# Transposed probability tiles in more PSUM banks, waits without a carrier instruction, and cross exponentials one slot later

### Which function is being tuned?

```python
x = x + self_attention(layernorm(x), q_w, q_b, k_w, k_b, v_w, v_b, o_w, o_b)
x = x + causal_attention(q=layernorm(x), k=ctx, v=ctx)        # 16 heads
h = layernorm(x)
logits = h @ W_gate.T                                         # 8 experts
rw = softmax(top_2(logits))
x = x + relu(h @ W_up.T) @ W_down.T + sum(rw) * (h @ W_expert)
```

### What does the change do?

`plan()` now also chooses a bank for each transposed tile. Candidates are the two t banks, and each m bank that no filler uses from two slots before to three slots after the tile's slot; the one whose last use began longest ago is taken. The wait ahead of a transpose, and that ahead of a filler, is for whatever held that bank before. `wait_alone`, which put a wait on an extra semaphore instruction of the engine, is replaced by an ordinary wait, which the next instruction carries itself, at six places: the maxima, the normalization statistics, the gate, GpSimd's scaling and two small ones. And ScalarE executes exponential `k` of a cross-attention pair one slot later, after that slot's copy of a transposed tile; exponentials of self-attention pairs stay where they were, and where a self-attention pair follows a cross one, the outstanding exponential goes first.

```diff
--- before.py
+++ after.py
@@ -173,10 +173,39 @@
         bank_of[key] = 2
         running.setdefault(z, []).append((key, 0))
         ended.setdefault(z + 1, []).append(key)
-    return bank_of, before, running, ended
-
-
-BANK_OF, BEFORE, RUNNING, ENDED = plan()
+    spans = [sorted((z, z + slots + held, key) for z, slots, held, key in jobs if bank_of[key] == n) for n in range(2)]
+    users = {n: [(z, end, key) for z, end, key in spans[n]] for n in range(2)}
+    latest = {("t", n): None for n in range(NTB)}
+    stamp = {("t", n): -10 ** 6 + n for n in range(NTB)}
+    turn_bank, turn_before = {}, {}
+    for P in range(NP):
+        for i in range(PAIRS):
+            z = PAIRS * P + i
+            choice = [("t", n) for n in range(NTB)]
+            for n in range(2):
+                if z > PAIRS and all(end + 2 <= z or start >= z + 4 for start, end, key in users[n] if key[0] != "T"):
+                    choice.append(("m", n))
+            at = {c: max([start for start, end, key in users[c[1]] if start < z], default=-10 ** 6) if c[0] == "m" else stamp[c]
+                  for c in choice}
+            best = min(choice, key=lambda c: at[c])
+            turn_bank[P, i] = best
+            if best[0] == "t":
+                turn_before[P, i] = latest[best]
+                latest[best], stamp[best] = ("T", P, i), z
+            else:
+                users[best[1]].append((z, z + 1, ("T", P, i)))
+    for n in range(2):
+        prior = None
+        for start, end, key in sorted(users[n]):
+            if key[0] == "T":
+                turn_before[key[1:]] = prior
+            else:
+                before[key] = prior
+            prior = key
+    return bank_of, before, running, ended, turn_bank, turn_before
+
+
+BANK_OF, BEFORE, RUNNING, ENDED, TURN_BANK, TURN_BEFORE = plan()
 
 
 def decoder_block(nc, dram):
@@ -265,7 +294,6 @@
         v_loaded, y_stored = [sem("v_loaded0"), sem("v_loaded1")], sem("y_stored")
         kraw_in = [sem("kraw_in0"), sem("kraw_in1")]
         stack_in = [[sem(f"stack_in{i}{h}") for h in range(2)] for i in range(2)]
-        dve_passed, pool_passed = sem("dve_passed"), sem("pool_passed")
         ln_stat, ln_mv, ln_eps, ln_rstd, ln_done = (sem(n) for n in ("ln_stat", "ln_mv", "ln_eps", "ln_rstd", "ln_done"))
         lnt_mm, lnt_hi, lnt_lo = sem("lnt_mm"), sem("lnt_hi"), sem("lnt_lo")
         q_mm, q_hi, q_lo = sem("q_mm"), sem("q_hi"), sem("q_lo")
@@ -296,6 +324,8 @@
         def emptied(key):
 
             kind, n, m = key if len(key) == 3 else (*key, 0)
+            if kind == "T":
+                return copied(n, m)
             return {"L": (lnt_lo, KC * n + m + 1), "Q": (q_lo, SELF_AT[n] + 1 if kind == "Q" else 0), "K": (k_lo, n + 1), "V": (v_out, NT * n + m + 1),
                     "O": (o_out, NT * n + m + 1), "FL": (fl_lo, KC * n + m + 1),
                     "FG": (gate_out, n + 1), "FU": (h_lo_done, KC * n + m + 1), "FE": (exp_out, NT * n + m + 1),
@@ -305,7 +335,8 @@
             return s_bank[(PAIRS * P + i) % NS][:, 0:PART * (i % NT + 1)]
 
         def turned_tile(P, i):
-            return t_bank[(PAIRS * P + i) % NTB][:, 0:T - PART * (i % NT)]
+            kind, n = TURN_BANK[P, i]
+            return (t_bank if kind == "t" else m_bank)[n][:, 0:T - PART * (i % NT)]
 
         def out_bank(key):
             return [*m_bank, pv_bank][BANK_OF[key]]
@@ -426,8 +457,8 @@
                         pe.wait_ge(p_done, PAIRS * own_rank(P) + NT * (h + 1))
                     else:
                         pe.wait_ge(p_exp, PAIRS * P + NT * (h + 1))
-                if PAIRS * P + i >= NTB:
-                    pe.wait_ge(*(copied(P, i - NTB) if i >= NTB else copied(P - 1, PAIRS + i - NTB)))
+                if TURN_BEFORE[P, i] is not None:
+                    pe.wait_ge(*emptied(TURN_BEFORE[P, i]))
                 dst = turned_tile(P, i)
                 for qb in range(kb, NT):
                     mm = nc.tensor.transpose(dst[:, chunk(qb - kb)],
@@ -614,7 +645,7 @@
 
                 h, qb = divmod(i, NT)
                 N = PART * (qb + 1)
-                wait_alone(dve, s_mm, PAIRS * P + i + 1, dve_passed)
+                dve.wait_ge(s_mm, PAIRS * P + i + 1)
                 nc.vector.tensor_tensor_reduce(probs[:, (2 * P + h) % 3, OFF[qb]:OFF[qb + 1]], score_tile(P, i),
                                                mask[:, T - N:T], -SCALE, BIG, ALU.add, ALU.min,
                                                negmax[:, P % 2, h, qb:qb + 1]).then_inc(s_max, 1)
@@ -643,14 +674,14 @@
                     dve.wait_ge(x_loaded[t], 16 * (j + 1))
                 src = xt if j < B else RES[j - B]
                 nc.vector.bn_stats(stats[:, t, :], src[:, t, :]).then_inc(ln_stat, 1)
-                wait_alone(dve, ln_stat, NT * j + t + 1, dve_passed)
+                dve.wait_ge(ln_stat, NT * j + t + 1)
                 nc.vector.bn_aggr(mv[:, t, :], stats[:, t, :]).then_inc(ln_mv, 1)
 
             def f_stats_of(f, t):
                 if t == 0:
                     dve.wait_ge(c_out, KC * (f + 1))
                 nc.vector.bn_stats(f_stats[:, t, :], RES[f][:, t, :]).then_inc(f_stat, 1)
-                wait_alone(dve, f_stat, NT * f + t + 1, dve_passed)
+                dve.wait_ge(f_stat, NT * f + t + 1)
                 nc.vector.bn_aggr(f_mv[:, t, :], f_stats[:, t, :]).then_inc(f_mv_done, 1)
 
             def split_lo(i, c):
@@ -757,7 +788,7 @@
                                           out_bank(("FG", f))[:, :].rearrange("p (t e) -> p t e", t=NT)[:, :, 0:NE])\
                         .then_inc(gate_out, 1)
                 if u == TURN_AT + 2:
-                    wait_alone(dve, gate_out, f + 1, dve_passed)
+                    dve.wait_ge(gate_out, f + 1)
                     for t in range(NT):
                         nc.vector.max(top[:, t, :], logits[:, t, :]).then_inc(g_step, 1)
                     dve.wait_ge(g_step, done + NT)
@@ -921,10 +952,15 @@
                     for key in ENDED.get(z, ()):
                         if key[0] not in ("O", "FE", "FD"):
                             empty(key)
-                    if 0 <= s + 1 < NP:
+                    P, k = divmod(z - 1 + PAIRS, PAIRS)
+                    if other(P // 2) and own((s + 1) // 2):
+                        exped(P, k)
+                    if own((s + 1) // 2):
                         exped(s + 1, i)
                     if 0 <= s < NP and i in T_ACT:
                         turned(s, i)
+                    if other(P // 2) and not own((s + 1) // 2):
+                        exped(P, k)
                     if s % 2 == 0 and 0 <= s // 2 - 1 < NG and i == 2:
                         context_hi(s // 2 - 1)
                     if s % 2 == 1 and other((s + 3) // 2) and i == 3:
@@ -940,18 +976,18 @@
             def scaled(P, h, qb):
 
                 if qb == 0:
-                    wait_alone(pool, r_done, 2 * own_rank(P) + h + 1, pool_passed)
+                    pool.wait_ge(r_done, 2 * own_rank(P) + h + 1)
                 tile = probs[:, (2 * P + h) % 3, OFF[qb]:OFF[qb + 1]]
                 nc.gpsimd.tensor_scalar(tile, tile, rsum[:, P % 2, h, qb:qb + 1], 0.0, ALU.mult, ALU.add).then_inc(p_done, 1)
 
             def ln_scale(j):
-                wait_alone(pool, ln_mv, NT * (j + 1), pool_passed)
+                pool.wait_ge(ln_mv, NT * (j + 1))
                 nc.gpsimd.tensor_scalar(veps[:, :], mv[:, :, 1], EPS, None, ALU.add).then_inc(ln_eps, 1)
                 pool.wait_ge(ln_eps, j + 1)
                 nc.gpsimd.tensor_tensor(rstd[:, :], veps[:, :], neg_half[:, 0:NT], ALU.pow).then_inc(ln_rstd, 1)
 
             def f_scale(f):
-                wait_alone(pool, f_mv_done, NT * (f + 1), pool_passed)
+                pool.wait_ge(f_mv_done, NT * (f + 1))
                 nc.gpsimd.tensor_scalar(f_veps[:, :], f_mv[:, :, 1], EPS, None, ALU.add).then_inc(f_eps, 1)
                 pool.wait_ge(f_eps, f + 1)
                 nc.gpsimd.tensor_tensor(f_rstd[:, :], f_veps[:, :], neg_half[:, 0:NT], ALU.pow).then_inc(f_rstd_done, 1)
```

### What did one profiled run look like?

One profiled execution on the slowest core, in us unless ns is written; L12 is line 12 of the kernel. 1 busy time (PEld: TensorE's weight loads), 2 busy tenths in 40 slices (PEclk: granted clock), 3 DMA queues, 4 the chain that ended last, 5 costly groups with the idle time before them and its releaser, 6 DMA issues.

```text
span 765.4 us, 14496 instructions
## 1 busy us (share of the span) xinstructions
PE 696.5 (91%) x4480; PEld 530.6 (69%) x4480; DVE 505.9 (66%) x1726; ACT 514.4 (67%) x1450; POOL 256.3 (33%) x390
## 2 busy tenths in 40 slices
PE   4998999989998998988768977899988999899998
PEld 3875787767777776765545745677766777677786
DVE  5567676666767766666757677767886667764622
ACT  6578877667777777677868676876777776773110
POOL 2645544323554346523542365311221101001000
PEclk9999999999999999999989987999989999999999
DMA  9553433346332553438544594434353443510101
GB/s 317 143 146 84 120 68 75 85 117 186 76 78 65 171 152 83 102 78 260 127 106 104 147 282 100 110 91 110 84 156 93 111 97 76 152 36 1 56 1 55
DMA packets 52331, 86.16 MB, mean 113 GB/s; under 512 B 8608, under 2 KB 16800, under 8 KB 52256
## 3 DMA queue, kind: packets, MB, share of 16 engines
q1 hardware_dynamic: 52256, 85.25, 42.5%
HBM read 27.55 MB, written 7.34 MB: 46 GB/s over the span
## 4 chain that ended last, share of the span: by engine, by line
PE 77%; ACT 7%; DVE 6%; issue 5%; POOL 2%; DMA 1%; SPq 1%; DVEq 0%; POOLq 0%
PE t L433 16%; PE m L472 14%; PE m L473 13%; PE m L474 13%; PE pv L466 10%; PE s L418 8%; ACT probs L838 3%; DVE probs L618 3%; ACT prob L847 2%; POOL probs L945 1%; PE m L487 1%; PE pv L487 1%; DMA prob<-in_kT 1%; DVE prob L628 1%; PE pv L573 1%
## 5 line engine op out<-in xcount | busy, mean ns | idle before, releaser
L838 ACT ACTIVATE probs<-probs,negmax 128x128 f32<-128x128 f32 (+3 forms) x512 | 285.7, 558 | 106.9 <-DVE negmax L618 99.3
L618 DVE CUSTOM_DVE_ANT_0 probs<-s,mask 128x128 f32<-128x128 f32 (+3 forms) x512 | 249.1, 488 | 153.5 <-PE s L418 151.5
L433 PE MATMUL t<-ident,probs 128*128 128x128 f32 x1280 | 234.6, 283 | 44.8 <-ACT prob L847 32.5
L433 PEld LDWEIGHTS t<-ident,probs 128*128 128x128 f32 x1280 | 161.2, 143 | 111.6 <-ACT prob L847 51.7
L418 PE MATMUL s<-stack 96*128 96x128 f32 (+3 forms) x512 | 204.2, 401 | 0.0
L945 POOL TENSOR_SCALAR probs<-probs,rsum 128x128 f32<-128x128 f32 (+3 forms) x256 | 132.7, 537 | 206.8 <-DVE rsum L632 202.5
L847 ACT ACTIVATE prob<-t 128x512 f32<-128x512 f32 (+1 forms) x256 | 136.1, 532 | 69.5 <-PE t L433 69.4
L628 DVE COPY prob<-t 128x256 f32<-128x256 f32 (+1 forms) x256 | 91.2, 356 | 22.9 <-PE t L433 22.4
L418 PEld LDWEIGHTS s<-stack 96*128 96x128 f32 x512 | 100.4, 196 | 8.4 <-DMA stack<-stage 0.3
L838 ACT ACTIVATION_READ_ACCUMULATOR probs<-probs,negmax 128x1 f32 x512 | 96.5, 189 | 0.0
L472 PE MATMUL m<-xT_hi,w_lo 128*128 128x512 f32 x192 | 79.8, 416 | 0.9 <-DVE xT_lo L684 0.9
(11 more groups left out here) (132 smaller groups left out, 915.8 us busy)
## 6 DMA issues: line engine op xcount, KB each, us to landing
stack<-stage SPq DMA_DIRECT2D x384, 128.0 KB, 2.3
xt<-in_x SPq DMA_DIRECT2D x16, 256.0 KB, 4.1
xres<-in_x SPq DMA_DIRECT2D x4, 1024.0 KB, 5.8
kraw<-in_ctxT SPq DMA_DIRECT2D x16, 256.0 KB, 2.9
cv<-in_ctx SPq DMA_DIRECT2D x16, 256.0 KB, 3.1
x<-xres SPq DMA_DIRECT2D x3, 1024.0 KB, 4.6
res<-x SPq DMA_DIRECT2D x8, 256.0 KB, 6.1
out<-res SPq DMA_DIRECT2D x2, 1024.0 KB, 4.5
```

What stands on the lines that cost most here:

```text
L433: mm = nc.tensor.transpose(dst[:, chunk(qb - kb)], probs[:, (2 * P + h) % 3, OFF[qb] + PART * kb:OFF[qb] + PART * kb + PART], ident[:, :])
L618: nc.vector.tensor_tensor_reduce(probs[:, (2 * P + h) % 3, OFF[qb]:OFF[qb + 1]], score_tile(P, i), mask[:, T - N:T], -SCALE, BIG, ALU.add, ...
L838: nc.scalar.activation(tile, tile, ACT.Exp, bias=negmax[:, P % 2, h, qb:qb + 1], scale=-1.0, accum_out=total).then_inc(p_exp, 1)
```

### What were the times without the change?

| what | value |
|---|---|
| median of 3 runs | 767.93 us (767.79 to 769.16) |
| profiled execution: time / span | 767.26 us / 765.4 us |
| TensorE matmul busy | 696.5 us (91%) |
| ScalarE busy | 514.4 us (67%) |
| VectorE busy | 505.9 us (66%) |
| GpSimd busy | 256.3 us (33%) |
| idle of TensorE before transposes L433 | 44.8 us |
| idle of ScalarE before exponentials L838 | 106.9 us |
| idle of VectorE before maxima L618 | 153.5 us |
| mean granted TensorE clock | 0.975 |

### Did it help?

Run time went down by 2.5%.

The changed kernel takes 747.11 us (median, 745.94 to 748.46) against 768.07 us. The ratio is 0.9746 with a 95% interval of 0.9713 to 0.9779: 21 us faster. The profiled execution took 747.34 us with a span of 745.4 us, against 767.26 and 765.4 us.

What follows compares the result with a forecast made beforehand. TensorE was taken to bound most of the kernel, with its waits for copies on the path. About a third of the ACT and DVE waits, 12 us, off and some 4 us back gave 8 us net: 760 us, range 750 to 767.

Steps and rivals of the forecast that it cites:

- That TensorE bounds the kernel: Most of the kernel: TensorE bounds it, but stops short where the change acts, at the transposes waiting for copies.
- its waits for copies lie on the path, and nothing later gives them back: Transposes at L433: waits of 32.5 us for ScalarE's copies and 5.6 us for VectorE's are on the path setting the end.
- The sum of the gain: Whole kernel: about a third of the ACT and DVE waits, 12 us, off, some 4 us back, 8 us net.
- the clock of 0.91 in one stretch: From 380 to 460 us: TensorE busy 65.67 of 80 us at granted clock 0.91, so order and buffers cost time.
- The two terms that were in the sum: Copy waits: 12 us of 38.1 taken off; some 4 us given back at ScalarE's own limit and the score banks.
- That ScalarE has no gap there: Unfilled slots: ScalarE works gapless on exponentials and copies, so more banks only move TensorE's wait by a slot or two.
- the row of an 80 us stretch: From 380 to 460 us: ScalarE (58.77 us busy) and VectorE (55.79) have room too, beside TensorE.
- That a separate waiting instruction costs 0.15 us on the chain: Chain score, maximum, exponential, copy: some 0.15 us leaves it (starts 0.19 against 0.04 us); worth nothing where VectorE has backlog.
- The way to the slower side: Fillers find banks still holding tiles behind late copies; ten or so new 0.4 us waits, near 771 us; slower 0.09.
- The other way: Later exponentials hold up ScalarE's later work; ten or so new 0.4 us waits, near 771 us; slower 0.09.

### Why was the prediction right in direction and too small?

Faster with 0.76 was right; 760 us was forecast with a range of 750 to 767, and 747 us was measured, so the gain was 21 us and not 8.

**The main cause.** TensorE stops far less at its transposes for a bank or for ScalarE's late copy, and is at full clock for more of its busy time. Most of this happens in the 155 us where fillers are thin: 15.0 of 19.3 us gained up to the last score lie there, 6.3 us of them less idle time and 8.7 us less busy time. TensorE had only two banks for transposed probabilities and stopped whenever ScalarE's copy came late behind exponentials, for 32.5 us in 50 places, 17.8 us of them in that stretch. Letting the tiles use empty filler banks alone brought 9.9 us and left 6.9 us of those waits. Moving the cross exponentials behind the copy alone brought 9.4 us. Together the two brought 13.6 us, so they overlap. Moving the waits onto their instructions alone brought 5.2 us, and beside the other two some 6 to 7 us.

**That TensorE bounds the kernel: right. That its waits for copies lie on the path, and nothing later gives them back: only in part.** Steps with a full load of fillers kept their length of 9.07 and 11.51 us; the steps with thin fillers lost the time. But with the filler banks alone the waits for copies ahead of transposes fell from 38.1 to 8.2 us, and TensorE's idle time as a whole only from 68.9 to 66.5 us. Most of the removed waits came up again at other places.

**The sum of the gain, 12 us of waits off and 4 us back, with TensorE's own busy time put at nothing: this is the step that failed.** The span fell by 20.0 us. Only 7.7 us of that are idle time of TensorE (68.9 to 61.2 us, span less busy). The other 12.3 us are its busy time, 696.5 to 684.2 us for the same 4480 matmuls, a term that the prediction left out; it quoted the clock of 0.91 in one stretch only as a sign of waiting. TensorE was busy at half clock for 35.5 us before and for 18.7 us after. If half of that is time lost, 8.4 of the 12.3 us come with the clock. That is an estimate from above: one score matmul of 96x384 took 0.67 us at half clock and 0.42 us at full. The rest, 3.9 us or more, is not explained; the ends of matmuls are modelled. With the filler banks alone it is the same picture: 8.1 of 10.5 us are busy time, and the busy time at half clock fell from 35.5 to 22.2 us.

**The two terms that were in the sum: both far too small, and their net right by luck.** About a third of the 38.1 us, 12 us, was to go, since ScalarE was said to work there without a gap. Four fifths went, 30.6 us; 7.5 us are left ahead of transposes. And not 4 us but 22.4 us came back: 9.3 us at the maxima through the three score banks, where the kernel before had none, 1.4 us at the value products, 1.3 us at fillers, and the rest at many small places. The net is 8.2 us by the listed waits, against 8 us in the prediction, but two errors of some 18 us each cancel in it.

**That ScalarE has no gap there: true of single slots, wrong for the stretch.** From 320 to 470 us it was busy for 110.9 of 150 us before, and for 117.7 us after the change. The gapless run of a few slots was read as a limit of the stretch. Probably it was a short backlog, which two more banks bridge until ScalarE catches up; no run shows this by itself. The prediction quoted the row of an 80 us stretch with ScalarE busy for 58.8 us and didn't put it into the sum.

**What the clock is by itself.** The kernel before with 137 added matmuls in empty slots had a mean clock of 0.991, above the 0.985 of the changed kernel, and took 765.1 against 767.2 us. So a high clock doesn't replace the removed stops. But those matmuls cost some 21 us of busy time (an estimate), so the run doesn't show that the clock is worth little; equal work at a mean clock of 0.998 had spans some 4 us shorter than at 0.991.

How stops and clock hang together is shown by windows of the kernel before (start and end, length, busy time of TensorE, its weight loads, VectorE, ScalarE and GpSimd, granted clock, share and rate of the DMA):

```profile
395.00:400.60 5.60, 2.57 (x18) 2.11 (x18) 3.08 (x14) 4.62 (x15) 5.43 (x9) 1.00 0.57 131
400.70:404.10 3.40, 3.25 (x16) 3.17 (x16) 0.52 (x3) 1.58 (x5) 1.11 (x4) 0.50 0.30 89
404.10:410.00 5.90, 3.93 (x27) 2.40 (x29) 5.78 (x17) 4.45 (x13) 4.32 (x5) 1.00 0.17 37
```

TensorE was busy for 2.57 of 5.6 us at full clock (2.4 GHz), and was then at half (1.2 GHz), just when it had work almost without a gap. In the Trainium skill, "TensorE: Matmul & The Clock Gate", Part 1, the clock has these two levels and is set by how busy TensorE has recently been; the trace agrees, with 1.00 and 0.50 and nothing between in windows that hold no change.

**That a separate waiting instruction costs 0.15 us on the chain: right.** In the kernel with the waits alone changed, the median start of a maximum after the end of the score it waited for went from 0.19 to 0.04 us. In the changed kernel:

```profile
516.96 0.36 PE L449 MATMUL s<-stack 96*128 96x256 f32 x1
...
517.36 0.42 DVE L649 CUSTOM_DVE_ANT_0 probs<-s,mask 128x256 f32<-128x256 f32 x1 [2.64 <-PE s L449]
```

Its worth was not given separately in the prediction. By itself it is a quarter of the gain. It hardly overlaps with the banks: banks and waits together brought 16.2 us, and 9.9 and 5.2 us alone. Once banks are free, TensorE waits for the maxima at its scores (11.1 us with the banks alone).

**The way to the slower side, fillers held up by tiles in their banks:** it exists and is small. Fillers wait 1.3 us for such a copy, once. The other way, later exponentials holding up ScalarE's later work, did not show as a loss: added to the other two parts, they still brought 4 to 5 us.

### What carries over to other kernels?

Whether an engine is a limit is read from its busy share over a whole stretch, not from a few slots in which it had no gap. What more buffers bring is not read from the waits at their place: here 30.6 us of such waits went and 22.4 us came back elsewhere, so the idle time of the whole engine is the check. When two parts of a change take away the same waits, one run of each alone and one of both show it: 9.9 and 9.4 us gave 13.6 us here. And where the clock falls after waits of TensorE, its busy time belongs in the sum beside the idle time: here 12.3 of 20.0 us were busy time, of which by estimate up to 8.4 us go with the clock.

### What was not expected of the hardware?

The clock fell without any long stop. Ahead of a fall at 445.1 us the longest wait of TensorE was 1.27 us, and it was busy for 3.28 of the 5 us:

```profile
440.00:445.00 5.00, 3.28 (x22) 2.29 (x20) 4.19 (x15) 4.82 (x17) 4.84 (x6) 1.00 0.90 245
445.00:448.40 3.40, 3.40 (x17) 1.58 (x21) 2.41 (x9) 2.62 (x9) 2.52 (x4) 0.51 1.04 382
```

The time of one unchanged kernel moves with it. In one set of 13 executions, the two of the kernel before with a mean clock of 0.984 and 0.989 had spans of 759.5 and 759.2 us, while the seven at 0.975 had 763.7 to 766.1 us; but one at 0.980 had 759.6 us and one at 0.982 had 764.4 us, so the mean clock doesn't tell all. The changed kernel shows it too: its four executions had 745.4, 744.9, 743.9 and 746.4 us at 0.985, 0.986, 0.991 and 0.993.
